# Pointwise stage of a convolution block: five tiles of 128 output channels and four column tiles of 32, in place of six tiles of 112

## What was changed

`M` becomes 128 and `NM` becomes 5, so that five full tiles hold 640 of the 672 output channels. The last `REST` = 32 channels are made once a turn, for all four subtiles (2 halves x 2 images) beside one another: each subtile goes to its own 32 columns of the array and its own 32 partitions of the bank `pl`. Over the high input channels, these matmuls take all 128 partitions of tile 1, with weights `wrh` that are zero on the other image's half. VectorE empties `pl` with one copy into `ul`, and four more DMAs a turn store it. A half-turn is now a group of three tiles and a group of two, the buffers go round by `bank(h, q, m)`, and the wait before each tile is that of the tile which had the buffer last. VectorE clears `wrh` once, and three more DMAs load weights.

```diff
-    M, NM = 112, 6
+    M, NM = 128, 5
+    REST = HALF + C3 - NM * M
+    TOP = C3 - REST
...
+        ul = st.sb("ul", [128, 2, SUB])
...
+        pl = st.ps("pl", [128, SUB])
...
-        NWL = 16 * 14
-        P, A, D = 2 * NM + 1, 7, 9
+        NWL = 16 * 17
+        P, A, D = 2 * NM + 2, 7, 8
...
+        def bank(h, q, m):
+            return (2 * NM * h + NM * q + m) % NBANK
+
+        def evacuated(n, q, m):
+
+            if m == 0:
+                return [(by_act, act_done(n, q, 0)), (by_dve, dve_done(n, q, 0))]
+            return [(by_act, act_done(n, q, m // 2))] if m % 2 == 0 else [(by_dve, dve_done(n, q, m // 2 + 1))]
...
-                sp.dma_start(u[FIRST:C3, b, bass.ds(back, T)].rearrange("(m p) t -> p m t", p=M),
+                sp.dma_start(u[FIRST:TOP, b, bass.ds(back, T)].rearrange("(m p) t -> p m t", p=M),
                              ut[:, h, e, 1:NM, :]).then_inc(stored[h], 16)
+                for q in range(2):
+                    g = REST * (2 * q + e)
+                    sp.dma_start(u[TOP:C3, b, bass.ds(back + (1 - q) * SUB, SUB)], ul[g:g + REST, h, :]).then_inc(stored[h], 16)
...
-            sp.dma_start(wlo[:, :], w1t[0:LO, :]).then_inc(weights, 16)
-            for p in (0, 64):
-                sp.dma_start(whi[p:p + 64, :], w1t[LO:C, :]).then_inc(weights, 16)
+            sp.dma_start(wlo[:, :], w1t[0:LO, 0:NM * M]).then_inc(weights, 16)
+            sp.dma_start(wrl[:, :], w1t[0:LO, NM * M:NM * M + REST]).then_inc(weights, 16)
+            sp.wait_ge(cleared, 1)
+            for e in range(2):
+                p = slice(64 * e, 64 * e + 64)
+                sp.dma_start(whi[p, :], w1t[LO:C, 0:NM * M]).then_inc(weights, 16)
+                sp.dma_start(wrh[p, e, :], w1t[LO:C, NM * M:NM * M + REST]).then_inc(weights, 16)
...
-                        for first in range(0, NM, NBANK):
-                            for m in range(first, first + NBANK):
+                        for group in ((0, 1, 2), (3, 4)):
+                            for m in group:
                                 wm = slice(m * M, (m + 1) * M)
-                                pe.wait_ge(*evacuated[m])
-                                if m == 3:
-                                    pe.wait_ge(by_dve, dve_done(n, q, 0))
+
+                                back = 2 * NM * h + NM * q + m - NBANK
+                                n0 = n - h if back >= 0 else n - h - 2
+                                back = back if back >= 0 else (18, 19, 17)[back + NBANK]
+                                h0, t0 = divmod(back, 2 * NM)
+                                for sem, value in evacuated(n0 + h0, *divmod(t0, NM)):
+                                    pe.wait_ge(sem, value)
...
+                    pe.wait_ge(by_dve, D * n + 7)
+                    for k in range(2):
+                        for i in range(4):
+                            q, e = divmod(i, 2)
+                            last = mm(pl[REST * i:REST * i + REST, :], wrh[:, e, :] if k else wrl[:, :],
+                                      xh[:, h, 1 if k else 2 * e, q * SUB:(q + 1) * SUB], start=k == 0, stop=k == 1,
+                                      skip_group_check=True)
+                    last.then_inc(product, 1)
...
-                        for m in (1, 3, 5):
+                        for m in (1, 3):
...
+                    dve.wait_ge(product, products(n, 1, NM))
+                    nc.vector.tensor_copy(by_row(ul[:, h, :])[:, ::-1, :], by_row(pl[:, :])).then_inc(by_dve, 1)
```

More of the change, by code:

```diff
@@ L177, in pointwise @@
         whi = st.sb("whi", [128, NM * M])
+        wrl = st.sb("wrl", [128, REST])
+        wrh = st.sb("wrh", [128, 2, REST])
         w2 = st.sb("w2", [HALF, 1])
@@ L310, in _ @@
                         cols = slice(q * SUB, (q + 1) * SUB)
-                        n1, q1 = (n - 1, 1) if q == 0 else (n, 0)
-                        evacuated = [(by_dve, dve_done(n1, q1, 2)), (by_act, act_done(n1, q1, 2)), (by_dve, dve_done(n1, q1, 3)),
-                                     (by_act, act_done(n, q, 0)), (by_dve, dve_done(n, q, 1)), (by_act, act_done(n, q, 1))]
-                        for first in range(0, NM, NBANK):
-                            for m in range(first, first + NBANK):
-                                wm = slice(m * M, (m + 1) * M)
-                                pe.wait_ge(*evacuated[m])
-                                if m == 3:
-                                    pe.wait_ge(by_dve, dve_done(n, q, 0))
+                        for group in ((0, 1, 2), (3, 4)):
+                            for m in group:
+                                wm = slice(m * M, (m + 1) * M)
+                                back = 2 * NM * h + NM * q + m - NBANK
[4 more added lines that the diff above has]
+                                    pe.wait_ge(sem, value)
                                 for e in range(2):
-                                    mm(pt[m % NBANK][e][:, :], wlo[:, wm], xh[:, h, 2 * e, cols], start=True, stop=False,
+                                    mm(pt[bank(h, q, m)][e][:, :], wlo[:, wm], xh[:, h, 2 * e, cols], start=True, stop=False,
                                        skip_group_check=True)
-                            for m in range(first, first + NBANK):
+                            for m in group:
                                 wm = slice(m * M, (m + 1) * M)
@@ L326, in _ @@
                                     p = slice(64 * e, 64 * e + 64)
-                                    last = mm(pt[m % NBANK][e][:, :], whi[p, wm], xh[p, h, 1, cols], start=False, stop=True,
+                                    last = mm(pt[bank(h, q, m)][e][:, :], whi[p, wm], xh[p, h, 1, cols], start=False, stop=True,
                                               skip_group_check=True)
                                 last.then_inc(product, 1)
+                    pe.wait_ge(by_dve, D * n + 7)
[6 more added lines that the diff above has]
+                    last.then_inc(product, 1)
                     pe.wait_ge(by_act, act_done(n, 1, 0))
@@ L352, in _ @@
                             for e in range(2):
-                                last = nc.scalar.activation(rows_back(0, h, e, m, q), by_row(pt[m % NBANK][e][:, :]), ACT.Copy)
+                                last = nc.scalar.activation(rows_back(0, h, e, m, q), by_row(pt[bank(h, q, m)][e][:, :]), ACT.Copy)
                             last.then_inc(by_act, 1)
-                    act.wait_ge(product, products(n, 1, NM))
+                    act.wait_ge(product, products(n, 1, NM + 1))
                     act.wait_ge(by_dve, D * (n + 1))
@@ L361, in _ @@
             dve.sem_inc(by_dve, D)
+            nc.vector.memset(wrh[:, :, :], 0.0).then_inc(cleared, 1)
             dve.wait_ge(weights, NWL)
```

18 lines of the change are left out of this document (9 added, 9 removed).

## The computation

```python
x = x + _L0_conv_ref(_gn(x), ...)
# in _L0_conv_ref, with c = 192, b = 4, h = w = 128
qkv = jnp.einsum('bchw,oc->bohw', x, qkv_w[:, :, 0, 0, 0])          # 576 outputs
qkv = _conv3d(qkv[:, :, None], qkv_dw_w, groups=3 * c, pad=1)[:, :, 0]
...
g = jax.nn.relu(jnp.einsum('bchw,oc->bohw', x, gate_w1[:, :, 0, 0]) + gate_b1[None, :, None, None])   # 96
g = jax.nn.sigmoid(jnp.einsum('bchw,oc->bohw', g, gate_w2[:, :, 0, 0]) + gate_b2[None, :, None, None])
g = jnp.nan_to_num(g, nan=0.0)
dynamic_k = jnp.floor(cpg * jnp.mean(g)).astype(jnp.int32)
```

## Where the time went without the edit

| | before |
|---|---|
| median of 3 runs | 7065.79 us (7042.19 to 7067.03) |
| profiled execution, its own time | 7062.04 us |
| profiled execution, span | 7060.4 us |
| mean granted TensorE clock | 0.887 |
| TensorE busy in the span | 5485.1 us (78%) |
| VectorE busy in the span | 5504.1 us (78%) |
| pointwise stage, first to last matmul | 182.86 to 1253.25 us |

### One profiled run, no edit

How to read it: one execution, slowest core, us unless ns; L and a number is a source line. 1 busy time by engine, 2 the same in 40 slices (tenths; PEclk the granted TensorE clock), 3 DMA queues, 4 the chain that set the end, 5 groups by cost and what they waited for, 6 DMA issues and landing times. The chain is left out here.

```text
span 7060.4 us, 79453 instructions
## 1 busy us (share of the span) xinstructions
PE 5485.1 (78%) x25018; PEld 2278.4 (32%) x25018; DVE 5504.1 (78%) x4277; ACT 3112.5 (44%) x3615; POOL 317.6 (4%) x492
## 2 busy tenths in 40 slices
PE   0999999799998677466665677769957887995887
PEld 0333333343333377333333222222212222221222
DVE  6333333799999799889897566659989995998998
ACT  0222222111121298345552000028867775886776
POOL 0111110000000000111211000000000000000000
PEclk9999999899999878678787777779978888997888
DMA  7566555899999999498886999956657774665775
GB/s 307 176 195 195 180 186 187 234 276 271 273 273 272 246 268 234 96 231 221 235 227 180 247 268 264 261 170 244 248 224 253 266 254 146 249 247 216 263 267 210
DMA packets 1168790, 1634.67 MB, mean 232 GB/s; under 512 B 80645, under 2 KB 901574, under 8 KB 1138886
## 3 DMA queue, kind: packets, MB, share of 16 engines
q1 hardware_dynamic: 830405, 1352.75, 62.8%
q10 hardware_dynamic: 314880, 201.39, 10.1%
q0 software_dynamic: 23424, 79.66, 4.5%
HBM read 975.88 MB, written 657.67 MB: 231 GB/s over the span
## 5 line engine op out<-in xcount | busy, mean ns | idle before, releaser
L509 PE MATMUL dw_p<-dw_it,dw_tt 128*128 128x512 f32 x2304 | 1027.9, 607 | 119.5 <-DVE dw_tt L425 81.7
L548 DVE SCALAR_TENSOR_TENSOR dw_vo<-dw_vi,keep_wv,dw_vo 128x2048 f32<-128x2048 f32 x384 | 903.1, 2352 | 13.6
L874 PE MATMUL bc_p<-bc_z,bc_wc 128*32 128x256 f32 x9216 | 570.6, 413 | 346.3 <-DVE bc_z L916 346.3
L321 PE MATMUL pw_p<-pw_xh,pw_wlo 128*112 128x512 f32 x1536 | 693.8, 601 | 182.9 <-POOL pw_xh L275 182.9
L916 DVE STREAM_TRANSPOSE bc_z<-bc_xp 96x1536 f32<-96x1536 f32 (+1 forms) x256 | 718.9, 2907 | 93.6 <-DMA bc_xp<-d 93.5
L1125 PE MATMUL ap_p<-ap_vt,ap_pw 96*96 96x512 f32 x1024 | 595.8, 748 | 181.2 <-DMA ap_xt<-in_x 177.8
L509 PEld LDWEIGHTS dw_p<-dw_it,dw_tt 128*128 128x128 f32 x2304 | 442.8, 194 | 704.7 <-issue 675.0
L526 ACT ACTIVATE dw_ot<-dw_p 128x512 f32<-128x512 f32 x384 | 215.8, 599 | 931.4 <-PE dw_p L509 662.6
L376 DVE COPY pw_ut<-pw_p 112x512 f32<-112x512 f32 x384 | 247.2, 686 | 379.6 <-PE pw_p L327 377.5
L874 PEld LDWEIGHTS bc_p<-bc_z,bc_wc 128*32 128x32 f32 x9216 | 320.6, 119 | 596.4 <-issue 431.6
L321 PEld LDWEIGHTS pw_p<-pw_xh,pw_wlo 128*112 128x112 f32 x1536 | 262.0, 177 | 607.1 <-issue 533.0
(11 more groups left out here) (317 smaller groups left out, 8827.8 us busy)
## 6 DMA issues: line engine op xcount, KB each, us to landing
u<-pw_ut SPq DMA_DIRECT2D x64, 2240.0 KB, 12.7
dw_it<-u SPq DMA_DIRECT2D x192, 512.0 KB, 10.7
d<-dw_ot ACTq DMA_DIRECT2D x192, 512.0 KB, 12.1
gr_qk<-d SPq DMA_DIRECT2D x128, 768.0 KB, 9.1
bb_d<-wb_bb SPq DMA_DIRECT2D x64, 1536.0 KB, 5.2
wf_bb<-bb_d SPq DMA_DIRECT2D x64, 1536.0 KB, 7.7
bc_xp<-d SPq DMA_DIRECT2D x216, 288.0 KB, 10.0
bc_xp<-d POOLq DMA_DIRECT2D x192, 288.0 KB, 9.1
```

Source lines behind the costliest of these rows:

```text
L321: mm(pt[m % NBANK][e][:, :], wlo[:, wm], xh[:, h, 2 * e, cols], start=True, stop=False, skip_group_check=True)
L509: mm = nc.tensor.matmul(po[c][:, :].rearrange("p (b w) -> p b w", b=B), tt[:, h, 3 * c + dx, 0:H], it[:, h, B * c:B * (c + 1), dx:dx + W], ...
L548: nc.vector.scalar_tensor_tensor(vo[:, h], src, w, vo[:, h], ALU.mult, ALU.add).then_inc(tapped, 1)
L874: mm = nc.tensor.matmul(po[q % NBANK][32 * c4:32 * c4 + 32, :, :], wc[:, c, dx, :, :].rearrange("p j r -> p (j r)"), z[:, h, c, :, dx:dx + ...
```

## Forecast, written ahead of the run

TensorE's issue was taken to bound the pointwise stage. 106.6 us saved there less 2.7 us of one-time costs gave 103.9 us off 7062.04 us, so 6958, with 6960 us taken; range 6938 to 6988 us.

## Measured

Run time went down by 1.6%.

| | before | after |
|---|---|---|
| median of 4 runs | 7066.41 us | 6943.74 us (6933.34 to 6958.55) |
| ratio, 95% interval | | 0.9836 (0.9808 to 0.9864) |
| five more rounds | 7061.93 us | 6937.77 us, ratio 0.9828 (0.9803 to 0.9853) |
| profiled execution, span | 7060.4 us | 6938.5 us |
| stage, start of its first to start of its last matmul | 1069.8 us | 964.0 us |

The change makes the kernel 1.6 to 1.7% faster.

The account below looks back on a forecast made before the run.

Parts of the forecast that it names:

- What was removed and added: Pointwise stage, TensorE: sixth-tile matmuls go, 5.15 us a turn; sixteen 32-column streams, four at once, add 1.72 us.
- start for each product: Rival, 32-column block: each product of two pays a start, 1.98 us a turn, kernel 6972 us; chance 0.12.
- serial streams: Rival, 32-column block: column tiles run one after another, 6.86 us in place of 1.72, kernel 7125 us; chance 0.03.
- late buffers: Rival, pointwise stage: PSUM comes free late, 0.3 to 1 us per group, 38 to 128 us; chance 0.06.
- the clock: Rival, pointwise stage: TensorE's clock falls to 0.887 under denser streams, stage 1085 us, kernel 7081 us; chance 0.02.
- Wider weights: Pointwise stage: loads of 128 columns, where bare, add 0.1 us a turn, between 0 and 0.2.
- Waits for buffers: Pointwise stage: tiles' waits for copies to free their buffers cost nothing, with 0.29 us to spare at the tightest.
- VectorE and the DMAs: Pointwise stage: fewer copies and the same bytes cost nothing, covered by 8 us of empty DMA and the second buffer.
- The sum for the stage: Pointwise stage: a turn 3.33 us shorter, 32 turns save 106.6 us.
- Once, at the start: Kernel start: three more weight loads delay it by +1.7 us at most, 0 if earlier bytes are the wait.
- Once, at the end: End of the pointwise stage: four more stores issued ahead of the last cost 0 to 5 us, taken as 1.
- a later stage gives time back: Stages after the pointwise stage: a sign that the forecast is wrong, if one of them loses some of the gain.

Follow-up runs that it names:

- e3: Changed kernel with TensorE's lo/hi order mirrored from group to group, six changes of shape a turn, not nine: pointwise stage 944.8 us, kernel 6924.92 us.
- e6: Changed kernel with the 32-column matmuls split, two subtiles at the end of each half-turn: pointwise stage 1022.2 us, 58.4 us more.
- e4: Changed kernel with the 32-column matmuls of a turn made twice: pointwise stage 1018.6 us, 54.8 us more.
- e5: Changed kernel with all four subtiles' last 32 channels in one column tile: pointwise stage 1128.1 us, kernel 7106.16 us.
- e8: Changed kernel with each large store in two DMAs, of 64 and 64 partitions: stage 963.7 us, way to the depthwise stage 41.7 us.
- e7: Changed kernel with each large store in two DMAs, of 112 and 16 partitions: stage 963.1 us, way to the depthwise stage 37.9 us.
- e9: Changed kernel with each large store in two DMAs, of 96 and 32 partitions: stage 964.2 us, way to the depthwise stage 37.5 us.
- second pair: Both kernels traced once more, unchanged: pointwise stage 1069.1 us before and 963.5 us after, ratio over five rounds 0.9828.
- first pair: The first traces of the kernel before and the changed kernel: pointwise stage 1069.8 us and 964.0 us, span 121.9 us shorter.

## Review

### Why the prediction was right, point by point

- **The bound.** TensorE's issue in this stage: right. It was busy all of the stage at a clock of 1.00 before and after, and four edits that changed its work (e3 to e6) moved the stage by what they changed, within 2 us of what was expected of each.
- **What was removed and added.** 5.15 us and 1.72 us a turn: right. e4 measures the block at 1.71.
- **The rivals.** None came true. The block has no start for each product and four tiles stream at once (e4), serial streams show only when they are forced (e5), the turn leaves no room for late buffers, and the clock stayed at 1.00.
- **Wider weights.** 0.10 us a turn was taken, within 0 to 0.2. Without it a turn would be 33.38 - 5.15 + 1.72 = 29.95 us, and 30.06 was measured: 0.11.
- **Waits for buffers.** Counted at nothing: right. The groups took 5.55 and 8.12 us where 5.5 and 8.1 were forecast, and e3, which leaves the least room, still lost nothing to its copies.
- **VectorE and the DMAs.** Counted at nothing in the stage: right. Even e8, with ten DMAs a turn and a DMA share of 0.85, left the stage at 963.7 us.
- **The sum for the stage.** 106.6 us forecast, 105.8 measured, 105.1 to 106.3 over the pairs of the two traces of each kernel. The bounds had a slip: with everything high, the block at 1.98 and the loads at 0.20, a turn wins 2.97 us and not 3.1, so 95 us and not 99 is the low end. The measured value is far from it.
- **Once, at the start.** +1.7 us taken. From the first load's issue to the first matmul it is 185.14 - 163.75 = 21.4 us, and was 182.86 - 162.81 = 20.1: +1.3. In the second pair it is 21.2 and 20.2, +0.9 to 1.0.
- **Once, at the end: the term that was mis-sized.** The prediction had "At the end four more stores are issued [...] so 0 to 5; I take 1", a loss. It was a gain of 4.7 us. The four stores were indeed issued, but I took the rate of the DMA engines as given ("Loads and stores move the same bytes"). The stores of the last turn moved at 379 GB/s where they had moved at 332, their work ended all at once, and the first was issued 0.4 us sooner. e7 to e9 show that the partitions of the stores count; how much of the gain is due to them stays open.
- **The median.** 6960 forecast, 6943.74 measured. Of the 16 us, 6 are the end and the start, 1 the depthwise stage, and the stage's own miss is 1 the other way. The rest, some 10 us, is no part of the mechanism; it is no more than what the score stage (21.5 us from trace to trace) and the applying of attention (34 us) do by themselves, but that it comes from there is not shown. That the median still fell inside the range is owed to the width added for such scatter, and in part to luck: the bounds of the sum alone, 6952 to 6970, miss it. The sign "a later stage gives time back" was met in the first pair, by 7.3 us in the branch convolution and the applying of attention, and not in the second; it can't tell much where a stage varies by 34 us.

### What to carry to other kernels

Where TensorE's issue is the bound, count its slots: a full tile, two tiles of half the rows side by side, or a quarter of the columns take the same slot, so left-over output channels belong in column tiles beside one another, four at a time. With four at once the block here cost 1.72 us a turn and the stage won 106 us; with two it would have given back 58 of them, and with one the stage is 58 us longer than before. After that, each change between tile shapes (0.2 us here) is worth removing by mirroring the order, as long as the reader that frees the first buffer is fast. And look at the store: here the one from all 128 partitions went with a higher rate than the one from 112, and a store in two halves of 64 partitions was the slowest.

### What the runs showed of the hardware that I had not expected

- The rate with the DMA engines full, the small stores included: 379 GB/s with the large store from 128 partitions, 332 from 112 (the kernel before), 300 from 112 and then 16, 297 from 96 and then 32, 227 from 64 and 64.
- Column tiles have an order of their own: streams to a free column tile start before streams that stand ahead of them in the program and wait for another tile (599.63 before 600.48 in e6, 607.48 before 607.91 in e5).
- The score stage, with nothing changed in it, takes 492.5 to 514.0 us from one execution to the next, and the applying of attention 795.6 to 829.4 us. A single pair of executions would have put 20 us too much on this change.
